# Graph attention layer: value product beside the scores, and bias, scores and row extreme in one VectorE instruction per head

### What does this kernel compute?

```python
h = jnp.maximum(_layernorm(x, axis=-1), 0.0)
q, k, v = (split_heads(h @ W.T) for W in (Wq, Wk, Wv))     # 16 heads of 32
a = jnp.einsum('bhnd,bhmd->bhnm', q, k) * 512 ** -0.5 + (adj + adj)[:, None]
row_nonzero = jnp.any(a != 0, axis=-1, keepdims=True)
a = jnp.where(row_nonzero, a, -jnp.inf)
p = softmax(a); p = jnp.where(jnp.isnan(p), 0.0, p)
o = jnp.einsum('bhnm,bhmd->bhnd', p, v)                    # heads joined again
out = x + o @ Wo.T
```

### Which lines change?

TensorE's order in a step becomes: output of the heads, all scores, value product, first query and key chunk, transposes of the new rows, second query and key chunk, output rows. The transposes take `bank_c`, which they share with the values, in place of `bank_b`. The bias plus scores and the row extreme become one instruction per head: `adj` is scaled by 2/SCALE, so that `(scores + adj2) * -SCALE` is the negated `a`, whose minimum is the negated row maximum; the exponential reads it with scale -1. The residual of a batch and the store move one step later, and the orders of VectorE, ScalarE, GpSimd and of the loads of the weights are changed to fit.

```diff
@@ tensor, step
             def step(t, _):
-                b = t + 1
-                if b.within(B):
-                    scores(b, range(KC // 2))
                 u = t - 1
-                b = t + 3
-                if b.within(B):
-                    pe.wait_ge(hT_low, b.of_pair.count(1, 2))
...
-                    qk_chunk(b, 0, bank_a)
                 if u.within(B):
                     transposed_output(u)
                 b = t + 1
                 if b.within(B):
-                    scores(b, range(KC // 2, KC))
+                    scores(b)
                 b = t + 3
                 if b.within(B):
...
+                    if (b + 1).within(B):
+                        pe.wait_ge(hT_low, b.count(1, 2))
+                    else:
+                        pe.wait_ge(v_saved, b.count(1))
+                    values(b)
+                    if (t - 2).within(B):
+                        pe.wait_ge(y_done, t.count(1, -1))
...
+                    qk_chunk(b, 0, bank_a)
                 b = t + LEAD
                 if b.within(B):
...
                     pe.wait_ge(h_normed, b.count(1, 1))
                     if (t + 3).within(B):
-                        pe.wait_ge(qk_saved, (t + 3).count(2, 2))
+                        pe.wait_ge(v_saved, (t + 3).count(1, 1))
...  (transposes of hn into bank_t, as before)
+                        pe.wait_ge(qk_saved, b.count(2))
+                    qk_chunk(b, 1, bank_b)
+                if u.within(B):
...
+                    pe.wait_ge(oT_low, u.count(1, 1))
+                    pe.wait_ge(qk_saved, (t + 3).count(2, 1))
+                    output_rows(u)
@@ scalar, order of a step
-   exponentials(t, 3); save_v(t+2); normalise_last(t); save_qk(t+3, 0); high_oT(t-1);
-   save_qk(t+3, 1); exponentials(t+1, 0 and 1); high_hT(t+5); exponentials(t+1, 2)
+   exponentials(t, 3); high_oT(t-1); normalise_last(t); save_v(t+3); exponentials(t+1, 0 and 1);
+   save_qk(t+3, 0); high_hT(t+5); exponentials(t+1, 2); save_qk(t+3, 1)
@@ vector
             def biased_max(b, part):
...
                 for r in (2 * part, 2 * part + 1):
-                    nc.vector.scalar_tensor_tensor(
-                        out=a[:, KC * r:KC * r + KC, :], in0=quad[r][:], scalar=SCALE,
-                        in1=adj2[:, b.parity:b.parity + 1, :].to_broadcast([P, KC, N]),
-                        op0=ALU.mult, op1=ALU.add).then_inc(biased, 1)
-                heads = slice(part * HEADS // 2, (part + 1) * HEADS // 2)
-                dve.wait_ge(biased, b.count(4, 2 * part + 2))
-                nc.vector.tensor_reduce(negmax[:, b.parity, heads], a[:, heads, :], AX.X, ALU.max,
-                                        negate=True).then_inc(max_done, 1)
+                    for c in range(KC):
+                        i = KC * r + c
+                        last = nc.vector.tensor_tensor_reduce(
+                            out=a[:, i, :], in0=quad[r][:, c, :], in1=adj2[:, b.parity, :], scale=-SCALE,
+                            scalar=3.0e38, op0=ALU.add, op1=ALU.min, accum_out=negmax[:, b.parity, i:i + 1])
+                    last.then_inc(biased, 1)
@@ vector, order of a step
-   turn_blocks(t, 0); reciprocals(t, 1); live_rows_only(t, 1); statistics(t+5); turn_blocks(t, 1);
-   aggregate(t+5); low_oT(t-1); norm_rows(t+5); biased_max(t+1, 0); biased_max(t+1, 1);
-   live_first_half(t+1); residual(t-1); low_hT(t+5)
+   turn_blocks(t, 0); statistics(t+5); residual(t-2); aggregate(t+5); reciprocals(t, 1);
+   live_rows_only(t, 1); norm_rows(t+5); biased_max(t+1, 0); turn_blocks(t, 1); low_oT(t-1);
+   biased_max(t+1, 1); live_first_half(t+1); low_hT(t+5)
@@ gpsimd, adj2
-                nc.gpsimd.tensor_tensor(adj2[:, b.parity, :], adjs[:, b.place, :], adjs[:, b.place, :],
-                                        ALU.add).then_inc(adj_doubled, 1)
+                nc.gpsimd.tensor_tensor(adj2[:, b.parity, :], adjs[:, b.place, :],
+                                        consts[:, 2:3].to_broadcast([P, N]), ALU.mult).then_inc(adj_doubled, 1)
```

More of the change, by code:

```diff
@@ L117, in preln_graph_attention @@
     with ctx:
-        W_NAMES = ("q", "k", "v", "o")
+        W_NAMES = ("v", "q", "k", "o")
         w_hi = [sb(f"w_hi_{n}", [P, KC, D], F32R) for n in W_NAMES]
@@ L150, in preln_graph_attention @@
         ident = sb("ident", [P, P])
-        consts = sb("consts", [P, 2])
+        consts = sb("consts", [P, 3])
         stage = [pr[:].rearrange("p h n -> p (h n)"), a[:].rearrange("p h n -> p (h n)"),
@@ L163, in preln_graph_attention @@
         bank_o = ctx.enter_context(nc.psum_tensor("bank_o", [P, KC, N], F32))
-        bank_t = bank_b[:].rearrange("p (c n) -> p c n", c=KC)
-        pT_banks = [bank_t, bank_c[:].rearrange("p (c n) -> p c n", c=KC)]
+        bank_t = bank_c[:].rearrange("p (c n) -> p c n", c=KC)
+        pT_banks = [bank_b[:].rearrange("p (c n) -> p c n", c=KC), bank_t]
         w_in = [sem(f"w_in{i}") for i in range(4)]
@@ L197, in preln_graph_attention @@
         biased = sem("biased")
-        max_done = sem("max_done")
         abs_done = sem("abs_done")
@@ L254, in _ @@
             load_x(Batch(0, 1))
-            load_weight(0, wqT)
-            load_weight(1, wkT)
+            load_weight(0, wvT)
+            load_weight(1, wqT)
+            load_weight(2, wkT)
             load_x(Batch(0, 2))
             load_x(Batch(0, 3))
-            load_weight(2, wvT)
             for n in range(BODY):
@@ L272, in step @@
             def step(t, halves):
+                u = t - 2
+                if u.within(B):
+                    store(u)
+                    b = u + 2 * BODY
+                    if b.within(B):
+                        load_x(b, halves)
                 if t.within(B):
@@ L281, in step @@
                                      ).then_inc(blocks_moved[t.parity], 16)
[L282 to L285, removed]
-                    if b.within(B):
-                        load_x(b, halves)
                 b = t + (BODY + 2)
@@ L295, in drain @@
                 if t.drained(B) == 0:
+                    store(t - 2)
                     store(t - 1)
@@ L312, in product3, with scores @@
                 return last
[L314 to L320, removed]
+            def scores(b):
+                pe.wait_ge(qk_saved, b.of_pair.count(2, 4))
+                if (b - 1).within(B):
                     pe.wait_ge(biased, b.count(4))
                 tok = slice(b.parity * N, b.parity * N + N)
-                for c in chunks:
+                for c in range(KC):
                     for r in range(R):
@@ L328, in scores @@
                                          qk[rows, b.pair_parity, c, 1, tok], start=True, stop=True)
-                if KC - 1 in chunks:
-                    last.then_inc(scores_ready, 1)
+                last.then_inc(scores_ready, 1)
             def qk_chunk(b, half, bank):
@@ L337, in qk_chunk, with values @@
                     if half == 0 and not (b - 1).within(B):
-                        pe.wait_ge(w_low, i + 1)
+                        pe.wait_ge(w_low, i + 2)
                     last = product3(bank[:, i * PAIR:(i + 1) * PAIR],
-                                    lambda k: w_hi[i][:, k, cols], lambda k: w_lo[i][:, k, cols],
+                                    lambda k: w_hi[1 + i][:, k, cols], lambda k: w_lo[1 + i][:, k, cols],
                                     lambda k: hi[:, k, :], lambda k: lo[:, k, :])
                 last.then_inc(qk_ready, 1)
+            def values(b):
+                hi, lo = h_hi[b.pair_parity], h_lo[b.pair_parity]
+                tok = slice(b.parity * N, b.parity * N + N)
+                product3(bank_c[:], lambda k: hi[:, k, tok], lambda k: lo[:, k, tok],
+                         lambda k: w_hi[0][:, k, :], lambda k: w_lo[0][:, k, :]).then_inc(v_ready, 1)
             def transposed_output(u):
@@ L383, in step @@
                 if b.within(B):
-                    scores(b, range(KC // 2, KC))
+                    scores(b)
                 b = t + 3
                 if b.within(B):
-                    if (t + LEAD - 1).within(B):
-                        pe.wait_ge(hT_low, t.count(1, LEAD))
-                    elif (b - 1).within(B):
+                    if not (b - 1).within(B):
+                        pe.wait_ge(w_low, 1)
+                    if (b + 1).within(B):
[5 more added lines that the diff above has]
+                        pe.wait_ge(y_done, t.count(1, -1))
+                    elif (b - 1).within(B):
+                        pe.wait_ge(qk_saved, b.count(2, -1))
+                    qk_chunk(b, 0, bank_a)
+                b = t + LEAD
+                if b.within(B):
+                    if not (b - 1).within(B):
+                        pe.wait_ge(ident_set, 2)
+                    pe.wait_ge(h_normed, b.count(1, 1))
+                    if (t + 3).within(B):
+                        pe.wait_ge(v_saved, (t + 3).count(1, 1))
+                    elif (b - 1).within(B):
```

(89 more changed lines are left out.)

### What did one profiled run look like?

How to read it: one execution, slowest core, us unless ns; L and a number is a source line. 1 busy time by engine, 2 the same in 40 slices (tenths; PEclk the granted TensorE clock), 3 DMA queues, 4 the chain that set the end, 5 groups by cost and what they waited for, 6 DMA issues and landing times.

```text
span 1922.6 us, 52786 instructions
## 1 busy us (share of the span) xinstructions
PE 1863.3 (97%) x17968; PEld 1608.2 (84%) x17968; DVE 1687.0 (88%) x2564; ACT 1326.9 (69%) x5259; POOL 537.0 (28%) x776
## 2 busy tenths in 40 slices
PE   7899999999999999999999999999999999999996
PEld 6788888888888888888888888888888888888885
DVE  5889988988988899889889889988898998899885
ACT  4666776776677677667767766776776677677665
POOL 1232222233222223323222332322232232223221
PEclk9999999999999999999999999999999999999998
DMA  4344443444444344444434434443443444344431
GB/s 140 81 117 112 111 118 108 111 116 110 111 112 117 108 112 115 110 112 111 117 108 111 115 111 112 112 116 108 112 115 110 112 112 116 109 111 116 111 93 39
DMA packets 153439, 211.32 MB, mean 110 GB/s; under 512 B 38208, under 2 KB 54592, under 8 KB 153408
## 3 DMA queue, kind: packets, MB, share of 16 engines
q1 hardware_dynamic: 153408, 210.92, 39.7%
HBM read 46.14 MB, written 33.55 MB: 41 GB/s over the span
## 4 chain that ended last, share of the span: by engine, by line
PE 38%; DVE 38%; issue 15%; ACT 5%; POOL 1%; DVEq 1%; DMA 1%; SPq 0%; POOLq 0%
DVE a L667 13%; PE bank_a L309 7%; DVE negmax L674 7%; PE bank_a L311 6%; PE bank_a L310 6%; PE bank_o L356 5%; DVE absmax L679 5%; DVE y L625 3%; DVE blocks L654 3%; DVE h_lo L611 3%; PE quad L327 2%; ACT pr L521 2%; ACT o_hi L515 2%; PE bank_b L309 2%; PE bank_b L311 2%
## 5 line engine op out<-in xcount | busy, mean ns | idle before, releaser
L489 ACT ACTIVATE pr<-a,negmax 128x128 f32<-128x128 f32 x2048 | 792.9, 390 | 12.7 <-DVE negmax L674 8.3
L790 POOL TENSOR_TENSOR pr<-pr,inv_live 128x512 f32<-128x512 f32 x384 | 394.4, 1041 | 1124.8 <-DVE inv_live L641 1124.8
L654 DVE STREAM_TRANSPOSE blocks<-pr 128x1024 f32<-128x1024 f32 x250 | 310.6, 1242 | 93.1 <-ACT pr L521 92.2
L489 ACT ACTIVATION_READ_ACCUMULATOR pr<-a,negmax 128x1 f32 x2048 | 387.2, 189 | 0.0
L498 ACT COPY qk<-bank_b 128x512 f32<-128x512 f32 x128 | 75.2, 588 | 391.8 <-PE bank_b L311 391.8
L667 DVE SCALAR_TENSOR_TENSOR a<-quad,adj 128x512 f32<-128x512 f32 x512 | 327.3, 680 | 0.1
L674 DVE TENSOR_REDUCE negmax<-a 128x8 f32<-128x1024 f32 x256 | 312.4, 1220 | 8.8
L679 DVE TENSOR_REDUCE absmax<-a 128x8 f32<-128x1024 f32 x256 | 309.8, 1210 | 0.3 <-issue 0.3
L309 PE MATMUL bank_c<-w_hi_v,h_hi 128*128 128x512 f32 x512 | 212.4, 415 | 0.0
L521 ACT ACTIVATE pr<-pr,inv_live 128x128 f32<-128x128 f32 x512 | 164.1, 391 | 69.1 <-DVE inv_live L641 69.1
L309 PE MATMUL bank_a<-w_hi_o,o_hi 128*128 128x512 f32 x512 | 202.4, 395 | 4.6 <-DVE o_lo L618 4.6
(11 more groups left out here) (67 smaller groups left out, 4150.9 us busy)
## 6 DMA issues: line engine op xcount, KB each, us to landing
prT<-blocks SPq DMA_DIRECT2D x2000, 64.0 KB, 2.0
xs<-in_x SPq DMA_DIRECT2D x128, 256.0 KB, 2.8
out<-y SPq DMA_DIRECT2D x128, 256.0 KB, 2.1
adjs<-in_adj SPq DMA_DIRECT2D x128, 64.0 KB, 2.4
pr<-in_L_gnn_Wq SPq DMA_DIRECT2D x1, 1024.0 KB, 7.0
a<-in_L_gnn_Wk SPq DMA_DIRECT2D x1, 1024.0 KB, 9.3
blocks<-in_L_gnn_Wv SPq DMA_DIRECT2D x1, 1024.0 KB, 11.4
prT<-in_L_gnn_Wo SPq DMA_DIRECT2D x1, 1024.0 KB, 9.4
```

The source lines that it names most:

```text
L489: last = nc.scalar.activation(pr[:, i, :], a[:, i, :], ACT.Exp, bias=negmax[:, b.parity, i:i + 1], scale=1.0, accum_out=sums[:, b.parity, ...
L654: nc.vector.transpose(blocks[b.parity][:, :, heads, :].rearrange("p j h q -> p h j q"), pr[:, heads, :].rearrange("p h (j m) -> p h j m", ...
L790: nc.gpsimd.tensor_tensor(pr[:, heads, :], pr[:, heads, :], inv_live[:, b.parity, heads].unsqueeze(2).to_broadcast([P, KC, N]), ALU.mult). ...
```

### What were the times without the change?

| | before |
|---|---|
| time, median of 3 (lowest to highest) | 1925.71 us (1925.57 to 1929.84) |
| profiled execution, span | 1922.6 us |
| TensorE matmuls busy | 1863.3 us (97%), 17968 |
| TensorE weight loads busy | 1608.2 us (84%) |
| VectorE busy | 1687.0 us (88%), 2564 |
| ScalarE busy | 1326.9 us (69%), 5259 |
| GpSimd busy | 537.0 us (28%), 776 |

### Faster or slower?

The edit cost 23.0% of the run time.

| | before | after |
|---|---|---|
| time, median | 1926.41 us | 2370.8 us (2362.67 to 2376.72) |
| ratio, 95% interval | | 1.2303 (1.2275 to 1.233) |
| span of the profiled execution | 1922.6 us | 2370.3 us |
| TensorE matmuls busy | 1863.3 us (97%) | 1995.5 us (84%) |
| VectorE busy | 1687.0 us (88%) | 1510.6 us (64%) |

The change makes the kernel 23% slower, 448 us of span or 3.5 us in each of the 128 batches. No engine fills the time now. The answer of after to the earlier trace rows is the same stretch: its columns are span, busy time of PE, PEld, DVE, ACT and POOL, granted clock, and DMA.

The account below looks back on a forecast made before the run. The prediction took TensorE to bound the kernel: 15 us from idle time and 28 us from fewer switches, together 43 us, less 10 us for added waits, gave 1893 us from 1926.41 us, with a range of 1870 to 1935 us.

Parts of the forecast that it names:

- The starting point: Steady part of the kernel: TensorE busy 197.63 of 200 us; other engines matter only where they make it wait.
- The 10 us taken off for waits that the new order will add: Residual and transposes now hang on other copies; 10 us of the 43 us gain was deducted for the added waits.
- The gain from idle time: TensorE idles 2.37 of 200 us, about 23 us of the span; the new order should remove most, say 15 us.
- The gain from fewer switches between small-tile and full matmuls: TensorE's order: five changes of kind a batch in place of seven, about 0.11 us each, 28 us over 128 batches.
- The danger from VectorE: VectorE has about 1.5 us spare a batch; 16 instructions with reads take 5.2 to 6.0 us for 5.16, still fitting.
- the strongest way to a loss: Reads cost VectorE their full 0.19 us, 16 heads take 7.4 us, VectorE becomes the bound, kernel ends near 2000 us.

### Why was the prediction wrong?

**The main cause.** The change puts VectorE's second block transpose behind bias instructions that wait for the next batch's scores. TensorE issues those scores behind the output of the heads, which waits for the block moves of the batch before. The last move lands 11.5 us behind the transpose: the 16 are issued on the sync queue 0.63 us apart, and the last takes 2 us to land. So each batch waits for the whole round of the last, 17.9 us in a turn of the trace and 18.3 in the mean in place of 14.6, and the kernel went from 1926 to 2371 us. The number that shows it: the kernel before with this one transpose moved late, and nothing else of the change, took 2388.6 us. (There the loop closes through the low part of the head outputs, which VectorE makes ahead of the transpose, and not through the scores.) With the transpose put back early in the changed kernel the time fell by 300 us, to 2070.6 us. A second loop of the same kind, which the change makes on ScalarE (the last normalisation behind the copy of the head outputs), held it there; with that order put back too it took 1962.7 us.

**The starting point, that TensorE bounds the kernel and the others matter only where they make it wait.** Right for before, and the right question. It was then answered for two of the engines, and never for the queue that issues the block moves. The moves' row of 11.5 us in a step of 14.6 us, with 1.9 us to spare, could be read from the timelines of before. The forecast also said that between the output rows and the value product the new order puts only scores, and nothing that needs fresh data from VectorE; but the output of the heads stands there too, and it needs the block moves, which follow VectorE's transpose. A step on that queue cannot start before the transpose, and where the transpose stands on VectorE was in the diff.

**The 10 us taken off for waits that the new order will add.** This is the term that failed. The new order added 347 us of waiting for the moves ahead of the output of the heads, where before had none, and a clock loss on top. No row stood behind the ten microseconds, and no wait of the new order had been followed back to what it hangs on. The range to 1935 us leaned on it.

**The gain from idle time, 15 us.** It was there and larger, but it does not need the new order, from which it was forecast. VectorE's lighter load alone gave it: with the new instruction only, TensorE's idle time fell from 2.37 to 0.04 us of 200 and the time to 1900.9 us, 25 us less than before.

**The gain from fewer switches between small-tile and full matmuls, 28 us.** The mechanism holds, the size was low. With the two loops taken out, TensorE's matmuls were busy 1820.8 us against 1863.0 us in the old order, 42 us less. The Trainium skill, in "TensorEngine Tiling (Array Packing)", Key Properties, says that changing the tiling mode drains TensorE; the scores in one piece, at 152.3 us in place of 185.5, agree with that, though no run takes the drain apart. In the changed kernel none of it reached the end, since TensorE was no longer the bound.

**The danger from VectorE.** The forecast named the accumulator reads as the strongest way to a loss, with 7.4 us for 16 heads and a time near 2000 us. A head takes 0.21 us from start to start, its read 84 ns and nearly all hidden, so that 16 heads take 3.4 us in place of 4.9. That rival had neither the mechanism nor the size: it stood for a loss of some 75 us, and 444 were measured.

**The clock.** It follows the waits, and it adds to them. TensorE idles 2.0 to 3.4 us ahead of the output of the heads, 2.7 in the mean. In the step shown, behind 3.3 us, it runs its scores in 1.82 us in place of 1.17 and its first value products 0.4 to 0.6 us apart in place of 0.23; the granted clock from 1018.65 to 1020.53 us is 0.50, the lower of its two levels (1.2 and 2.4 GHz), and 0.91 over the run. The Trainium skill says in "TensorE: Matmul & The Clock Gate", What's actually happening, that the clock is set by how busy TensorE has been recently, and the runs agree: with four moves fewer on the loop, and 0.7 us of idle time in a step, the clock was 1.00 in the same stretch. Output of the heads and scores both lie on the loop, so the slow clock makes it longer: they were busy 182.0 and 229.6 us, against 139.9 and 152.3 with both orders put back. That is 119 of the 444 us, 0.9 us a batch.

**What stays open.** With both orders put back the kernel is still 37 us slower than before and 62 us slower than with the new instruction alone, although its matmuls are 42 us shorter. In one step of two TensorE still waits up to 1.8 us for the moves. Moving the residual behind the transpose was to free this and made it 78 us slower. The trace shows why: the store of y, which waits for the residual, stands ahead of the moves on the sync queue, and the first move was issued 1.85 us behind the transpose in place of 0.03. Whether the rest goes with that queue's order too was not tried.

### What carries over to other kernels?

In a software pipeline, an instruction moved on one in-order engine inherits every wait that stands ahead of it. Before an order is changed, follow each moved instruction once around: what it now waits for, who issues that and behind what, and whether the path comes back to it; the sum over that loop is a lower bound of the step, whatever the engines' busy shares say. Queues that issue transfers belong in that sum with their whole row of issues, and a long row that is hidden with little to spare is the first thing that a new order will uncover. Judge the parts of a combined change apart: here one half was worth 25 us and the other cost 470.

### What did the runs show of the hardware?

- A block move of 64 KB costs the sync queue 0.63 us from issue to issue (16 in 10.0 us), and each lands about 2.0 us after the start of its issue. Leaving out 4 of 16 took 2.52 us off the row.
- The fused instruction with an accumulator output is two instructions on VectorE, 286 ns and 84 ns, but they start every 0.21 us. It takes 3.4 us for 16 heads where four wide additions and two maxima took 4.9.
- Idle times of 2.0 to 3.4 us in each step brought TensorE to its lower clock for the next matmuls in most steps: 102 of 124 rows of scores were slow, and the granted clock was 0.90 from 800 to 1000 us. With 1.6 to 1.8 us in each step, in the kernel with the transpose put back alone, and with 0.7 us, in the kernel with 12 moves, the clock was 1.00 in the same stretch, and only four rows of scores and one were slow.
- Scores issued in one row of 32 small-tile matmuls took 1.17 us; in two rows of 16 they took 2 x 0.73 us, and the first full matmul behind each row came late as well.
